# Two exponentials of the expert gates moved forward in ScalarE's queue

### Which function is being tuned?

```python
def _L1_ffn_ref(x, sW1, sb1, ..., gW, gb):      # x: normed tokens, B = 8 batches of 576 tokens, 64 features
    all_out = _experts_mlp(x, ...)               # 4 experts: relu(x@eW1) 128, relu(@eW2) 64, @eW3 64
    shared = _shared_mlp(x, ...)                 # relu(x@sW1) 64, relu(@sW2) 128, @sW3 64
    gates = softmax(x @ gW + gb, axis=-1)        # 4 gates a token
    topv, topi = top_k(gates, 2)
    topw = softmax(topv, axis=-1)
    sel = take_along_axis(all_out, topi[:, :, None, :], axis=-1)
    gated = sum(sel * topw[:, :, None, :], axis=-1)
    return shared + gated
h = h + _L1_ffn_ref(_layernorm(h, axis=-1), ...)
```

### Which lines change?

Both exponentials go forward in ScalarE's queue, with their waits unchanged: the first from behind the second expert's eviction (`e1`, 1) to directly behind `shared1`, the second from behind `shared2` to directly behind the first expert's eviction (`e1`, 0). The evictions keep their order among themselves; no other engine's program is changed.

```diff
             for b in range(B):
                 hidden(("shared1", b), h1[0:S, :], tail.sb1[:, 0:1])
+                act.wait_ge(s_g, STEPS_OF_GATING * b + 2)
+                nc.scalar.activation(ge[:], gc[:], ACT.Exp).then_inc(s_ga, 1)
                 hidden(("e1", b, 0), g1[:, 0, :], tail.b1[:, 0:1])
+                act.wait_ge(s_g, STEPS_OF_GATING * b + 7)
+                nc.scalar.activation(te[:], tc[:], ACT.Exp).then_inc(s_ga, 1)
                 if b >= 2 and b % 2 == 0:
                     summed(b // 2 - 1)
                 if b + 1 < B:
                     turned_tokens(b + 1)
                 hidden(("e1", b, 1), g1[:, 1, :], tail.b1[:, 1:2])
-                act.wait_ge(s_g, STEPS_OF_GATING * b + 2)
-                nc.scalar.activation(ge[:], gc[:], ACT.Exp).then_inc(s_ga, 1)
                 if b >= 2:
                     act.wait_ge(*full(("out", b // 2 - 1)))
                 hidden(("shared2", b), h2[:, b % 2, :], tail.sb2[:, 0:1])
-                act.wait_ge(s_g, STEPS_OF_GATING * b + 7)
-                nc.scalar.activation(te[:], tc[:], ACT.Exp).then_inc(s_ga, 1)
                 hidden(("e1", b, 2), g1[:, 2, :], tail.b1[:, 2:3])
```

### What did one profiled run look like?

How to read it: one execution, slowest core, us unless ns; L and a number is a source line. 1 busy time by engine, 2 the same in 40 slices (tenths; PEclk the granted TensorE clock), 3 DMA queues, 4 the chain that set the end, 5 groups by cost and what they waited for, 6 DMA issues and landing times. The chain is left out here.

```text
span 6647.8 us, 215010 instructions
## 1 busy us (share of the span) xinstructions
PE 6329.4 (95%) x87868; PEld 4226.7 (64%) x87868; DVE 5542.3 (83%) x7389; ACT 5281.9 (79%) x5177; POOL 325.9 (5%) x373
## 2 busy tenths in 40 slices
PE   8869999999999999999999999999999978899998
PEld 7746666666666666666666666666666644455555
DVE  3369999999999999999999999999999967455552
ACT  2259998998999899989998998999899957455553
POOL 0011111000000000000000000000000000000000
PEclk8889999999999999999999999999999979899998
DMA  2011110110111011101110110111011100000000
GB/s 67 30 39 36 42 37 24 37 42 28 33 40 40 24 36 41 38 24 37 41 35 26 36 43 26 33 41 40 24 35 43 38 5 1 8 29 29 29 29 8
DMA packets 111252, 215.23 MB, mean 32 GB/s; under 512 B 19925, under 2 KB 32773, under 8 KB 109767
## 3 DMA queue, kind: packets, MB, share of 16 engines
q1 hardware_dynamic: 106436, 188.32, 9.4%
q0 software_dynamic: 576, 9.44, 0.4%
q10 hardware_dynamic: 3278, 3.44, 0.2%
HBM read 175.09 MB, written 21.36 MB: 30 GB/s over the span
## 5 line engine op out<-in xcount | busy, mean ns | idle before, releaser
L1371 PE MATMUL l_score<-l_unit,l_sel 128*32 128x288 f32 x67584 | 4300.9, 409 | 67.4 <-DVE l_unit L1087 28.0
L1218 ACT ACTIVATE l_unit<-l_q,l_xdup 128x2304 f32<-128x2304 f32 x1920 | 4118.3, 2209 | 107.0 <-PE l_score L1371 70.6
L1371 PEld LDWEIGHTS l_score<-l_unit,l_sel 128*32 128x32 f32 x67584 | 2800.9, 109 | 1419.2 <-issue 345.8
L1087 DVE TENSOR_SCALAR l_unit<-l_q,l_xdup 128x2304 f32<-128x2304 f32 x2304 | 3232.0, 1410 | 59.0 <-PE l_score L1371 56.1
L1129 DVE SCALAR_TENSOR_TENSOR l_wide_acc<-l_row,l_minus_k,l_wide_acc 128x576 f32<-128x576 f32 x1512 | 1218.1, 809 | 0.0
L2209 DVE TENSOR_REDUCE mq_mx<-mq_wide 128x1 f32<-128x576 f32 (+1 forms) x320 | 240.2, 751 | 227.4 <-PE mq_wide L2384 227.2
L951 POOL TENSOR_TENSOR l_vbs<-l_vb,l_bvb 128x64 f32<-128x64 f32 x288 | 220.3, 765 | 3659.1 <-PE l_score L1395 3520.5
L1242 ACT ACTIVATE l_e<-l_e,l_vb 128x576 f32<-128x576 f32 x288 | 223.0, 774 | 181.8 <-DVE l_e L1140 167.7
L2303 ACT ACTIVATE mq_p<-mq_wide,mq_nmx 128x576 f32<-128x576 f32 (+1 forms) x320 | 233.7, 735 | 118.7 <-DVE mq_nmx L2211 118.7
L1250 ACT COPY l_at<-l_turn 128x512 f32<-128x512 f32 x288 | 166.5, 578 | 164.4 <-PE l_score L1395 143.6
L1170 DVE COPY l_at<-l_score 64x128 f32<-64x128 f32 x288 | 80.1, 278 | 162.3 <-PE l_score L1395 143.9
(11 more groups left out here) (391 smaller groups left out, 4225.0 us busy)
## 6 DMA issues: line engine op xcount, KB each, us to landing
l_row<-q_scratch SPq DMA_DIRECT2D x512, 288.0 KB
q_scratch<-l_signed_q SPq DMA_DIRECT2D x72, 144.0 KB, 4.1
fno_w_modes<-in_f_modes POOLq DMA_DIRECT2D x4, 2304.0 KB, 9.6
ta_cr<-ctx_scratch SPq DMA_DIRECT2D x8, 1152.0 KB, 5.4
ctx_scratch<-ta_c_out SPq DMA_DIRECT2D x8, 1024.0 KB, 4.3
fno_lhs<-fno_spec SPq DMA_DIRECT2D x32, 72.0 KB, 2.2
fno_lhs<-fno_spec ACTq DMA_DIRECT2D x32, 72.0 KB, 2.3
ctx_scratch<-ta_c_out SPq DMA_DIRECT2D x8, 128.0 KB, 4.3
```

Source lines behind the costliest of these rows:

```text
L1087: nc.vector.tensor_scalar(unit[:, (KEYS * p + g) % RING, :, :].rearrange("p a t -> p (a t)"), q[:].rearrange("p a t -> p (a t)"), xdup[:, ...
L1218: nc.scalar.activation(unit[:, (KEYS * p + g) % RING, :, :].rearrange("p a t -> p (a t)"), q[:].rearrange("p a t -> p (a t)"), ACT.Relu, b ...
L1371: last = mm(score[32 * j:32 * j + 32, 2 * (p % 3) + half, 0:288], sel[:, j, 15 - g:47 - g], unit[:, (KEYS * p + g) % RING, j, 288 * half:2 ...
```

### How fast was the old version?

| What | Before |
|---|---|
| median of 3 runs (lowest to highest) | 6648.21 us (6647.15 to 6654.55) |
| the profiled execution: its own time, its span | 6649.73 us, 6647.8 us |
| TensorE, VectorE, ScalarE busy over the span | 95%, 83%, 79% |
| mean granted TensorE clock over the span | 0.972 |
| stretch 6476 to 6648 us (experts): busy of 172 us | TensorE 148.14, VectorE 47.64, ScalarE 65.85 us |

### What happened to the run time?

Change in run time: -0.35%.

| | Before | After |
|---|---|---|
| median (lowest to highest), 7 runs each | 6649.09 us (6646.51 to 6654.55) | 6626.03 us (6621.24 to 6631.89) |
| the profiled execution: its own time, its span | 6649.73 us, 6647.8 us | 6626.02 us, 6624.2 us |
| mean granted TensorE clock over the span | 0.972 | 0.972 |

The ratio is 0.9965, with a 95% interval of 0.9954 to 0.9977: the changed kernel is faster by 15 to 31 us. The whole interval lies beyond the 0.2% that the chances speak of.

The account below looks back on a forecast made before the run. TensorE was taken to set the pace in the experts' stage. From 6648 us, 17 us of waits and 14 us of clock were subtracted, giving 6617 us, range 6606 to 6634; 6631 us if the clock gives nothing.

Parts of the forecast that it names:

- the chances: Whole kernel: chance of faster by over 0.2% 0.88, within 0.2% 0.09, slower 0.03.
- Both hang on the same thing: TensorE's 17.3 us wait before the gate-weight transposes, 10.9 gating chain and 6.4 residual addition, comes from the late first exponential.
- The weights 3 to 4 us earlier: Gating chain: first exponential starts some 4 us earlier, gate weights ready 3 to 4 us earlier, removing all 17.3 us.
- The evictions behind the exponentials absorbed by the three-tile ring: ScalarE's evictions now behind the exponentials start a few tenths of a microsecond later, which the ring should absorb.
- way to a slower kernel: ScalarE holds evictions back 1.5 us per batch, TensorE stops 12 us, weights still late: 6660 us; chance of slower 0.03.
- The clock term: Experts' stage: low-clock stretches, mostly after longer holes, cost an estimated 18 us; 14 us come back without holes.

### Why was the prediction right, and which term was mis-sized?

**The main cause.** The first exponential no longer stands behind evictions that wait for TensorE, and so TensorE's own wait ahead of the transposes of the gate weights is gone. The groups by line show 17.3 us of it before, in all eight batches, and none after. In the experts' stage TensorE's idle time fell from 18.9 to 1.8 us and its busy time by 7.3 us, together the stage's 24.4 us; the medians differ by 23.1 us (6649.09 to 6626.03).

**"Both hang on the same thing": right.** The prediction put the whole wait, the part that ends with the residual addition included, down to the first exponential's late place in ScalarE's queue. With that exponential alone moved, and the second left where it was, the wait fell from 17.3 to 1.3 us, and the kernel took 6628.28 us, against 6622.01 us with both moved on the same chip. So the second exponential's move matters only in the even batches from 2 on, by 0.4 us each. In batch 5 of the kernel before, the exponential's input was ready at 6584.32 us and ScalarE free at 6585.44, yet it began at 6589.72, behind two evictions and the copies of the turned tokens, all of which wait for TensorE. The Trainium skill, page "TensorE: Matmul & The Clock Gate", section "Architectural detail: the array is 16× 32×32, not 1× 128×128", says that ScalarE and VectorE work their queues strictly in order; the trace agrees with that by these 5.4 us.

**The weights 3 to 4 us earlier: right, and a little more.** The prediction let the gating chain's last result, the gate weights, come that much sooner. Measured from the start of the batch's first expert product they came 4.4 us earlier in batch 5 (4.54 in place of 8.92 us), with 2.7 us to spare.

**The evictions behind the exponentials absorbed by the three-tile ring: nearly right.** The prediction let evictions start a little later without TensorE noticing, as it has three PSUM tiles to fill in turn. Its way to a slower kernel had ScalarE held up by VectorE's results for 1.5 us in every batch. In the changed kernel ScalarE waits for an exponential's input only in this line (engine, line, what it waited for: total us, times, longest):

```profile
ACT me_te L2757 <- DVE me_tc L2662: 1.4, 3, 0.5
```

That is 1.4 us over three batches. One price was missed. The exponentials' table load, which runs ahead of the first exponential in batches 0 and 3, now stands in front of the first expert's eviction. In batch 3 that delays TensorE. The group of the load (count | busy us, mean ns | idle before):

```profile
L2754 ACT ACT_TABLE_LOAD x2 | 2.6, 1283 | 0.0
```

and TensorE's timeline from the second expert's product to the transposes, in batch 3 and in batch 5:

```profile
6532.90 1.24 PE L2796 MATMUL me_wide<-xt,ta_w 128*128 128x288 f32 x4
...
6537.56 0.75 PE L2856 MATMUL me_wide<-ident,me_tw 128*5 128x128 f32 x5
...
6566.29 1.24 PE L2796 MATMUL me_wide<-xt,ta_w 128*128 128x288 f32 x4
```

In batch 5 it is 3.99 us (to 6570.28), in batch 3 it is 4.66: 0.7 us once. Where no load stands there, the ring did absorb the shift.

**The clock term: the step that failed.** The prediction said that the stretches of low clock "mostly follow the longer holes" (the holes are TensorE's waits), priced them at 18 us and took 14 us back once the holes were gone. The same 719 products took 7.3 us less, about half of that; the missing 6.7 us are most of the 9 us by which the time came out above the predicted 6617 us, though within the range of 6606 to 6634.

The low stretches of the kernel before, told by the steps that take longer than the same step elsewhere, fall into three kinds. The first products of the stage, behind a longer wait, lose 4.2 us to the clock, and in the changed kernel still 3.3. Three stretches, in batches 0, 3 and 6, set in at the end of a hole or within 1 us behind it (waits of 3.03, 3.04 and 2.07 us); the other five holes, of 1.6 to 2.3 us, have none there. Batch 3 before, the transposes and the products behind them:

```profile
6550.44 1.21 PE L2856 MATMUL me_wide<-ident,me_tw 128*5 128x128 f32 x5 [3.04 <-DVE me_tw L2677]
6551.59 3.04 PE L2864 MATMUL me_wide<-me_g,ta_w 128*64 128x288 f32 x16
```

and after, where the transposes take 0.75 us (shown above):

```profile
6538.23 2.16 PE L2864 MATMUL me_wide<-me_g,ta_w 128*64 128x288 f32 x16
```

These three cost 4.5 us in sum, and none of them is left in the traces of the other kernels, whose waits there are 0.6 us at most. The other six stretches, 16.5 us, set in within the products that spread the gate weights, which contract over five rows, or shortly behind them, 5 us and more after the end of the hole. Of this kind the changed kernel still has six, at partly other batches, for 15.4 us. So the mistake was to put down to the holes what mostly hung on the spreading products. In the changed kernel no such hole is left, and yet a window of 4 us shows this:

```profile
6509.00:6513.00 4.00, 4.00 (x9) 1.93 (x8) 2.20 (x9) 0.84 (x2) 0.00 (x0) 0.50 0.01 4
```

TensorE is busy in all of it at a granted clock of 0.50, the lower level, 1.2 GHz. When the spreading products of the changed kernel were padded with zeros from 5 to 128 rows, at the same duration, the clock in the stage rose from 0.87 to 0.99, TensorE's busy time fell from 144.4 to 129.1 us, and the kernel took 6609.8 us. That is 41.7 us below the kernel before, measured beside it; the change alone gained 23.1 and 25.4 us in its two comparisons. Padding the gate products from 4 to 64 columns instead moved nothing (6622.18 against 6622.01 us for the change). The Trainium skill, page "TensorE: Matmul & The Clock Gate", section "What's actually happening", has the clock set by how busy TensorE has been. The three stretches at the holes agree with that; the window above shows that the profile's busy share does not stand for it here.

**What stays open.** The 4.5 us at the holes are read from one trace of the kernel before. The times support a gain of that size but do not prove it: with the holes filled by 16.3 us of unused products, the kernel before gained 4.4 us by the medians, with an interval of 0.9986 to 1.0004 for the ratio. In which batches the spreading products lower the clock differs from kernel to kernel (9.8 us are lost there in the trace with the holes filled, against 16.5), and why was not found. And 128 rows with the holes in place were not tried.

### What carries over to other kernels?

A small operation in an in-order queue costs what its successors' chain waits for, not its own 0.2 us: look for the time between its input's end and its start (5.4 us here), and move it ahead of evictions that wait for a busier engine. Before a clock gain is added to a forecast, ask of each low stretch what TensorE did just before it, holes and products alike, and test the candidates one at a time: here padding the five-row spreading products was worth 15.3 us of busy time, twice the 7.3 us that came with the holes' removal. Moving an operation that needs a table load (ScalarE's load of its function table, 1.28 us here) moves the load too, so look at what it then stands in front of.

### What did the runs show of the hardware?

The products that spread the gate weights took the same 2.2 us for eight matmul instructions at full clock over five rows and over 128 rows (the added ones zero), but the granted clock in and shortly behind them differed. With five rows it fell to 0.50 in six of the eight batches of the changed kernel. With 128 rows it was 1.00 throughout, after the first products of the stage. TensorE was idle for only 1.8 us of the stage in both. In the kernel with 128 rows the bias products, four at a time over five rows, ran at a clock of 1.00 all the same. So what in the spreading over five rows the clock answers to was not found.
